# Order of the Vector engine's work in a batch: group 5's and group 6's products against linear attention and the top-k search

**Profile.** The page is one execution under the profiler, slowest core; times in us unless marked ns, Lnnn a source line. Parts: engine busy times, 40 slices in busy tenths (PEclk is TensorE's granted clock), DMA queues, the critical chain, the costliest instruction groups (busy, mean ns, idle before and its releaser), DMA issues.

```text
span 10792.9 us, 168314 instructions
## 1 busy us (share of the span) xinstructions
PE 6693.8 (62%) x20046; PEld 3849.0 (36%) x20046; DVE 8321.7 (77%) x41127; ACT 3856.4 (36%) x10954; POOL 7977.6 (74%) x8205
## 2 busy tenths in 40 slices
PE   4666666666666666656666666666666666666663
PEld 3333333333333333333333333333333333333331
DVE  6787787787777877877877778778778787787783
ACT  1333333333333333333333333333333333333332
POOL 2777777777777777777777777777777777777777
PEclk7777777777777777777777777777777777777776
DMA  1333333333333333333333333333333333333333
GB/s 39 104 104 104 105 104 104 104 102 104 104 103 105 104 103 105 104 104 105 104 104 104 104 105 103 103 105 103 104 106 104 104 105 104 105 103 104 105 103 98
DMA packets 448034, 1103.28 MB, mean 102 GB/s; under 512 B 150127, under 2 KB 184238, under 8 KB 446958
## 3 DMA queue, kind: packets, MB, share of 16 engines
q0 software_dynamic: 393920, 1076.63, 34.9%
q1 hardware_dynamic: 53038, 17.77, 0.6%
HBM read 1085.34 MB, written 8.45 MB: 101 GB/s over the span
## 4 chain that ended last, share of the span: by engine, by line
POOL 51%; DVE 19%; issue 19%; PE 8%; DMA 2%; DVEq 1%; ACT 0%; POOLq 0%; SPq 0%; ACTq 0%; PEldq 0%
POOL ring L432 51%; DVE half_i L1120 5%; DVE half_s L1115 4%; PE ps_mix L643 3%; DMA ring<-table,x_index 2%; DVE expert L1159 2%; DVE best_p L1146 1%; DVE ring L1191 1%; DVE masked_v L1155 1%; DVE best_s L1140 1%; PE ps_pair L618 1%; PE ps_pair L621 1%; PE ps_wide L634 1%; PE ps_wide L524 1%; PE ps_wide L491 1%
## 5 line engine op out<-in xcount | busy, mean ns | idle before, releaser
L432 POOL DMA_INDIRECT ring<-table,x_index x8192 | 7969.4, 973 | 2699.1 <-issue 2465.1
L643 PE MATMUL ps_mix<-ring,cst 128*128 128x512 f32 x4096 | 2449.1, 757 | 805.5 <-ACT ring L798 805.5
L798 ACT ACTIVATE ring<-ring,value 128x128 f32<-128x128 f32 x8192 | 2452.3, 387 | 550.8 <-DVE value L1198 550.8
L1191 DVE SCALAR_TENSOR_TENSOR ring<-ring,x_expert 128x128 f32<-128x128 f32 x8192 | 1838.8, 286 | 1008.4 <-DMA ring<-table,x_index 1003.7
L643 PEld LDWEIGHTS ps_mix<-ring,cst 128*128 128x128 f32 x4096 | 989.2, 250 | 2060.3 <-issue 1166.3
L565 PE MATMUL ps_wide<-masked_v,weights 128*128 128x272 f32 x4096 | 1006.3, 400 | 27.5 <-DVE picked L1063 23.5
L485 PE MATMUL ps_tr<-cst,xhat 128*128 128x128 f32 x512 | 150.1, 389 | 1311.9 <-DVE xhat L953 1311.9
L565 PEld LDWEIGHTS ps_wide<-masked_v,weights 128*128 128x128 f32 x4096 | 759.0, 190 | 290.6 <-DVE picked L1063 117.7
L1191 DVE DVE_READ_ACCUMULATOR ring<-ring,x_expert 128x1 f32 x8192 | 662.2, 81 | 0.0
L1067 DVE TENSOR_REDUCE hashed<-picked 128x136 f32<-128x544 f32 x512 | 548.3, 1071 | 47.1 <-issue 0.4
L485 PEld LDWEIGHTS ps_tr<-cst,xhat 128*128 128x128 f32 x512 | 68.7, 180 | 1443.1 <-DVE xhat L953 1416.7
(11 more groups left out here) (209 smaller groups left out, 10300.7 us busy)
## 6 DMA issues: line engine op xcount, KB each, us to landing
emb_rows<-emb SPq DMA_DIRECT2D x15872, 0.5 KB
ring<-table,x_index POOLq DMA_INDIRECT x8192, 3.0
out<-out_rows SPq DMA_DIRECT2D x128, 64.0 KB
w_sb<-w POOLq DMA_DIRECT2D x2, 512.0 KB, 6.3
b_row<-ids_safe SPq DMA_DIRECT2D x62, 1.0 KB
ring<-wq POOLq DMA_DIRECT2D x1, 512.0 KB, 8.0
ring<-keysT POOLq DMA_DIRECT2D x1, 512.0 KB, 8.7
ring<-wblk SPq DMA_DIRECT2D x1, 256.0 KB
```

The source lines that it names most:

```text
L432: pool.indirect_dma_start(out=ring[:, g % RING, s, :, :].rearrange("p a d -> p (a d)"), out_offset=None, in_=table, in_offset=bass.Indirec ...
L643: mm = pe.matmul(ps_mix[:, :, :], ident, ring[:, g % RING, 4 * n:4 * n + 4, 1, :], start=(first and n == 0), stop=(g % (GROUPS // TILES) = ...
L798: ins = act.activation(ring[:, g % RING, s, 1, :], ring[:, g % RING, s, 1, :], ACT.Copy, scale=value[:, g % RING, s:s + 1])
L1191: ins = dve.scalar_tensor_tensor(row, row, 1.0, x_expert[:, t, :], ALU.mult, ALU.mult, accum_out=dot[:, g % 2, s:s + 1])
```

**Starting point.**

| | before |
|---|---|
| median of 3 executions | 10822.66 us (10792.94 to 10823.21) |
| the profiled execution | 10794.76 us, span 10792.9 us |
| GpSimd (POOL) busy | 7977.6 us, 74% |
| Vector engine (DVE) busy | 8321.7 us, 77% |
| TensorE (PE) matmul busy | 6693.8 us, 62% |
| ScalarE (ACT) busy | 3856.4 us, 36% |
| gathers `ring<-table` | 8192, mean 973 ns of GpSimd each |
| chain of waits that ended last | POOL 51%, DVE 19%, issue 19%, PE 8% |
| granted TensorE clock, mean | 0.743 |

**Computes.**

```python
def _L0_ffn_ref(queries, Wq, bq, keys, w_down_embed, w_up_embed):   # N_HEADS 8, E 128, TOP_K 8
    qh = (q_tok @ Wq.T + bq).reshape(-1, H, 2, HALF)
    sub_scores = jnp.einsum('nhcf,hcef->nhce', qh, keys)
    s, idx = jax.lax.top_k(sub_scores, K)
    all_scores = (s[:, :, 0, :, None] + s[:, :, 1, None, :]).reshape(-1, H, K * K)
    all_idx = (idx[:, :, 0, :, None] * E + idx[:, :, 1, None, :]).reshape(-1, H, K * K)
    best_s, best_pos = jax.lax.top_k(all_scores, K)
    indices = jnp.take_along_axis(all_idx, best_pos, axis=-1)
    w_down = w_down_embed[indices]
    w_up = w_up_embed[indices]
    x = jax.nn.gelu(jnp.einsum('nd,nhkd->nhk', q_tok, w_down))
    vals = x * jax.nn.softmax(best_s, axis=-1)
    out = jnp.einsum('nhk,nhkd->nd', vals, w_up)
```

**Patch.** In `head`, the Vector engine's fixed order becomes another; no instruction is added or removed and the other engines' programs stay. Before, ten of group 5's products stood ahead of the linear attention's one instruction and six behind it. Now the linear attention comes first, then the eight products of group 5's first half; the second half's eight come behind the first pair of heads of the top-k search. Group 5's multiplication by the gates moves from the first to the third pair. The eight products of group 6's first half, two of which stood behind each pair, now come after the numbers have been handed over.

```diff
@@ -1242,10 +1242,9 @@
                 if tower:
                     second_ffn(it + 1)
                     normalise(it + 1, h, xhat)
-                dots(5, it, range(0, 10))
                 if tower:
                     linear_attention(it + 1)
-                dots(5, it, range(10, GROUP))
+                dots(5, it, first)
                 if tower:
                     linear_attention_out(it + 1)
                 finish(0, it)
@@ -1254,14 +1253,16 @@
                 for pair in range(HEADS // 2):
                     if tower:
                         top_halves(it + 1, pair)
-                    dots(6, it, first[2 * pair:2 * pair + 2])
                     if pair == 0:
+                        dots(5, it, second)
+                    elif pair == 2:
                         values(5, it)
                 if tower:
                     choose(it + 1)
                     mark(0)
                     sum_numbers()
                     hand_over_numbers(0)
+                dots(6, it, first)
 
             def tail(it, tower=True, groups=True, next_one=True, gathered_first=False):
 
```

**Estimate beforehand.** GpSimd's stream of gathers was taken as the bound: 10793 us less 106 us of waits for numbers gives 10687 us, put a little higher at 10694 us because two timed executions were 30 us longer; range 10655 to 10770 us.

**Effect.** Change in run time: -0.65%.

| | before | after |
|---|---|---|
| median | 10819.95 us | 10751.85 us |
| lowest and highest | 10792.94 to 10823.21 | 10738.36 to 10758.57 |
| the profiled execution's span | 10792.9 us | 10736.5 us |

The ratio is 0.9935, with a 95% interval of 0.9921 to 0.9948: 0.65% faster. The forecast was 10694 us, in a range of 10655 to 10770 us.

A forecast was written before the change was run, and what follows sets the result against it.

The forecast's parts named there:

- The wait goes away: GpSimd's 63 waits for the next batch's numbers, 1.98 us each, shrink to the 0.3 us gap, saving 106 us.
- What held the numbers back: Vector engine's search waits for group 5's second half; hung on the first half, numbers lead by 8 to 10 us.
- GpSimd is already continuous otherwise. So 10793 - 106 = 10687 us: GpSimd's gather stream: beyond the removed wait nothing changes and extra lead is worth nothing, giving 10687 us for the profiled execution.
- the term put at nothing: The gathers' own time on GpSimd: the sum 10793 - 106 = 10687 us allowed no change in it.
- The way to a slower kernel: Ring slots freed late behind the search stall GpSimd 2.9 us in 63 batches, 183 us, ending about 10870 us; slower 0.03.

**Why the prediction was right, and where its size was off.**

**The main cause.** The kernel became faster because GpSimd, whose stream of 8192 gathers bounds it, no longer waits for the next batch's expert numbers. The search for them stood behind the landing of group 5's second half, for which the Vector engine waited 8.25 us a batch in the mean before; after, it does not wait there in any batch with a search. It now hands the numbers over 7 to 12 us early, where they were 0.57 to 1.82 us late: 63 waits of 124.9 us in all became gaps of the ordinary 0.3 us, and the pauses between gathers fell by 104.7 us. Half of that was given back: the gathers' own time rose from 7969.4 to 8021.6 us, by 52.2 us, because gathers now start earlier within the Vector engine's long instructions with two inputs in SBUF and are held up longer by them. The profiled span fell by 56.4 us. The median fell by 68 us, to 10751.85 us, where the forecast was 10694 us, 129 us less than the median then known (10822.66 us).

**The wait goes away: right.** The prediction reckoned with 106 us of removable wait, and 104.7 went. It is a case in which a share of the chain would have misled: 19% of the chain before lay on the Vector engine, but a detour round it saves only what its late hand-over cost GpSimd, 1.68 us in a batch of 165.

**What held the numbers back: half right.** The prediction said that they hung on the landing of group 5's second half, that they would hang on its first half and lead by 8 to 10 us. The lead is 9.6 us in the median (7.05 to 12.01), so the size came out, but by luck: the landing of group 5 no longer holds the search at all. It hangs on TensorE's part of the linear attention, for which the Vector engine now waits 305.6 us in 64 times, 5.0 us at most (before: once), a chain that starts at the landing of group 4. That wait is harmless, since the lead covers it.

**Which part did it: either.** With group 5's reordering alone the kernel took 0.9889 of the time before, with group 6's alone 0.9933, with both 0.9935. The first removes all the waits for the numbers and the second all but 33.7 us. Behind a wait of 1.68 us a batch, 1.7 us or more out of the path are nearly enough, and the two parts don't add up. Group 5's part alone was even faster than both, because the gathers started elsewhere under the same instructions: they took 7948.7 us in all, 72.9 us less than after the whole change.

**The step that failed: "GpSimd is already continuous otherwise. So 10793 - 106 = 10687 us".** It took the 106 us off the profiled span before and left the gathers' own duration out of the sum, as if fixed. It is not: about one gather in twelve takes over 1 us (695 of 8192 before, 640 after), and the excess over 945 ns sums to 227.9 us before and 280.1 us after. So the term put at nothing measured 52.2 us, and only the width of the range (to 10770 us) took it in. A gather that starts well inside a Vector engine instruction with two inputs in SBUF ends about 0.82 us after that instruction does, against 0.95 us for a whole gather undisturbed (619 of the 640 long ones after the change). The bucket search's comparison (rot_hit, 1.23 us) held up gathers by 20.6 us before and by 55.8 us after; the two instructions that mark the chosen experts by 102.9 and 113.5 us. With the comparison's rotations and hits left in PSUM, no gather that started under it was long (0 of 126, though 67 of them started where two inputs in SBUF would have made them long), the gathers' time fell to 7961.9 us and the kernel to 0.9901 of the time before.

The Trainium skill, page "SBUF — State Buffer", section "Who interferes with whom", says that a Vector engine instruction with two SBUF inputs contends with a GpSimd instruction that reads SBUF, and that one with at most one SBUF input, outside the modes that use both ports, does not. The traces agree: 0 of 393 to 407 gathers that started under the one-input reduction (hashed) were long in the five traces, 63 of 124 under rot_hit after the change. The same section says of tensor_tensor that in a probe it did not stall DMA, and infers that building descriptors needs the write interface. Here tensor_tensor did hold up these indirect gathers, which read their row numbers from SBUF, by up to 1.3 us, and for them the measurement decides.

**Why the collisions moved: argued in part.** Before, GpSimd started each batch on the Vector engine's hand-over; now its stream runs through, the numbers come 7 to 12 us ahead and the Vector engine's work falls elsewhere in the 1.25 us from gather to gather. A comparison that starts 0.07 us after a gather's start costs nothing and one that starts 0.07 us before costs 1.0 us. That the starts moved is shown by the count of where in each instruction every gather starts, which gives the excess under rot_hit and under the longer of the two marking instructions to within 0.2 us. That nothing in the new order makes for such starts, so that the 52.2 us are bad luck, is my reading: group 5's part alone gave 20.7 us less than before, but no run shifted the Vector engine's work and changed nothing else.

**The way to a slower kernel did not come.** The prediction feared ring slots that come free late, for 2.9 us in each batch. GpSimd's waits put down to slots are 2.4 us in all, 8 gaps of the ordinary length.

**To carry to other kernels.**

When one engine's stream bounds a kernel, write its time as pauses plus own durations, and read both before and after: here 104.7 us came off the pauses and 52.2 us went onto the durations. A hand-over that is late by 1.7 us is worth 1.7 us, however long the path behind it; once it is early, more lead buys nothing. In a kernel bound by GpSimd's gathers, look at which Vector engine instructions run across their starts, and give long two-input ones an input in PSUM where the bank is free anyway: one such move took the span from 10736.5 to 10677.9 us here, in part by moving the other starts.

**What the runs showed of the hardware.**

An indirect gather on GpSimd takes 0.94 to 0.95 us undisturbed, and up to 2.2 us when it starts under a Vector engine instruction with two SBUF inputs. Held up so, it ends 0.81 to 0.84 us after that instruction (619 of the 640 gathers over 1 us after the change, 664 of 695 before). One that had started 0.07 us before such an instruction was not held up. Where a gather was held up, the comparison rot_hit itself lost nothing: 1224 to 1227 ns. Where a gather started within about the first 0.04 us of a two-input instruction, it was the Vector engine that lost a little, and not the gather: rot_hit took up to 1300 ns before the change, and the shorter marking instruction (is_choice) up to 893 ns after it, where its median is 823.
